# The gated network's Hadamard input made for three of four graphs inside the cross attention, with GpSimd doing the butterflies

## The chip, the cores and the metric

One core of one Trainium2 chip runs the whole program as one launch. The metric is the device time of that core in microseconds (us). Engine names: PE is TensorE, DVE is VectorE, ACT is ScalarE, POOL is GpSimd, SP is SyncE, which here only issues DMAs.

## The reference, cut to what matters

The residual stream x has 4 graphs of 512 rows of 512 numbers. Four layers add to it; the last two are the ones of this case.

```python
x = x + _L1_xattn_ref(_layernorm(x), ctx_512, Wq, w_kc_q, w_kc_kv, W_qr, W_kr, Wo)   # 16 heads
x = x + _L1_ffn_ref(_layernorm(x), SU_ug, SU_dp, Wscale_ug, Wscale_dp, W_up, W_gate, W_down)

def _L1_ffn_ref(input, SU_ug, SU_dp, Wscale_ug, Wscale_dp, W_up, W_gate, W_down):
    x = fwht(input * SU_ug) / SCALE          # Walsh-Hadamard transform over the 512 columns
    x_up = x @ W_up.T * (Wscale_ug[:INTER] * SCALE)
    x_gate = x @ W_gate.T * (Wscale_ug[INTER:] * SCALE)
    x = jax.nn.silu(x_gate) * x_up
    x = fwht(x * SU_dp) / SCALE
    return x @ W_down.T * (Wscale_dp * SCALE)
```

Every layer works on a graph by itself, so the gated network's input of graph b is known as soon as the cross attention has made its last addition to graph b.

## The kernel before

Four stages follow each other, each a block with one instruction stream an engine: graph attention, routed network, cross attention (`cross_attention_step`, L1060) and gated network (`gated_ffn_step`, L1631). Engines meet between blocks. x stays in SBUF (`x_res`, 16 tiles of 128 rows).

**Cross attention.** All streams walk the same steps j from -10 to 134. A step has two tiles of scores (128 query rows by 512 keys), 128 steps in all, 32 (`GRAPH`) a graph. In step j PE does in this order: the scores of the step's two tiles (L1282, 4 matmuls), a quarter of a later head pair's query projection (L1300, 3 matmuls; none in the last steps of a graph), a side job if the step has one, the transposes of the two tiles of step j - 1 (L1341, 8), one output tile (L1356, 6) and half of a head's latent product (L1369, 6). DVE takes the maximum (L1508), ACT the exponential (L1419), DVE the reciprocal of the sum (L1513), POOL multiplies the tile by it (L1269), and PE transposes it one step later. A transposed tile is copied out in two parts, high by ACT (L1452) and low by DVE (L1559); such a pair of fp32r parts stands for one fp32 number in three matmuls (`PRODUCTS`). Side jobs share one PSUM bank, `side_ps`: the keys of a head pair (L1312), the transposed normalized input `y` (L1317, from `x_y_row`, which DVE makes at L1503 one step earlier), values, and in the first graph the folded weights (L1323 and L1328, the latter one full fp32 matmul). Side u may start only when DVE has emptied side u - 1 (`side_low`). At step 22 of a graph POOL also turns the next graph's context (three operations, L1256 to L1259, `rope`), and at step 24 it splits it (L1251, `flat`). After a graph's last addition DVE takes its row statistics (L1579), in steps 8 to 11 of the next graph.

**Gated network.** Weights are taken in 16 chunks g of 128 hidden units. For each graph b: `up_gate` (L1773, 24 matmuls of 512 columns), SiLU on ACT (L1845), the product on DVE (L1924), its split on ACT and POOL (L1849, L1722), `down` (L1784, 12 matmuls) and the addition to `x_res` on DVE (L1931). PE runs `up_gate` of a graph before `down` of the one before. Ahead of chunk 0, each graph's input must be made: DVE normalizes (`normed`, L1892, 4 tiles), PE transposes (`turns`, L1745, 16), ACT copies with the signs (L1831), DVE does the butterflies over the four column blocks (`butterflies`, L1902 and L1903: two steps, each an add and a subtract of 1024 numbers a row), PE multiplies by a 128x128 Hadamard matrix (`mix`, L1756, 4 fp32 matmuls), and ACT and DVE split the result (L1837, L1910). The order written out in the PE stream is:

```python
turns(0); mix(0); turns(1)
for b in range(B):
    up_gate(0, 0, b, first=True)
    if b + 1 < B: mix(b + 1)
    if b + 2 < B: turns(b + 2)
    if b: down(0, 0, b - 1)
```

At the end SP stores each graph in one DMA of 1 MB (L1704) after its last addition.

## Time and profile before

| what | us |
|---|---|
| median of 3 runs | 2057.66 |
| lowest, highest | 2055.04, 2058.46 |
| the profiled execution, its own time | 2057.53 |
| its span, first to last instruction | 2055.7 |
| PE busy in the span | 1868.2 (91%) |
| DVE, ACT, POOL busy | 1330.2, 990.8, 825.7 |

Times below are from the start of the span. The cross attention's last vector operation ends at 1433.31 us, and the first matmul of the gated network's second chunk, from which on its loop is regular, starts at 1519.32 us. A busy PE is pipelined work: where rows are read for PE's pace, the distance between starts counts.

### The profile page before, as it was taken

Reading aid. Unit: us, or ns where it says so; the run is one execution under the profiler, and the core shown is the slowest. Engines: PE = TensorE matmul, PEld = TensorE weight load, DVE = VectorE, ACT = ScalarE, POOL = GpSimd, SP = SyncE. Lnnn points to the kernel's source line nnn. Section 1 sums busy time; section 2 is a strip of 40 time slices with the busy share of each in tenths; the row PEclk is TensorE's granted clock in tenths of the full one; section 3 lists DMA queues with packets and bytes.
Section 4 is the critical chain, followed back from the end, with each engine's and each line's share of the span. In section 5 each row is a group of like instructions: output and inputs, shape, how many; then the busy total and the mean of one; then the engine's idle time right before and its main releaser. Section 6 shows DMA issues by size and latency. Waiting matters only on the chain. (4 is left out here: it accounts for less than half of the span.)

```text
span 2055.7 us, 25217 instructions
## 1 busy us (share of the span) xinstructions
PE 1868.2 (91%) x8708; PEld 1344.3 (65%) x8708; DVE 1330.2 (65%) x2719; ACT 990.8 (48%) x2087; POOL 825.7 (40%) x553
## 2 busy tenths in 40 slices
...
GB/s 182 109 50 92 52 91 60 86 54 200 164 0 165 140 174 177 141 153 146 162 133 165 153 137 160 142 125 54 33 16 17 30 16 31 16 31 16 31 0 82
DMA packets 83053, 194.56 MB, mean 95 GB/s; under 512 B 9456, under 2 KB 35312, under 8 KB 77168
## 3 DMA queue, kind: packets, MB, share of 16 engines
...
## 5 line engine op out<-in xcount | busy, mean ns | idle before, releaser
L1269 POOL TENSOR_SCALAR x_expo<-x_expo,x_rsums 128x512 f32<-128x512 f32 x256 | 400.0, 1570 | 348.3 <-DVE x_rsums L1513 347.4
L1419 ACT ACTIVATE x_expo<-x_score_ps,x_neg_max 128x512 f32<-128x512 f32 x256 | 176.3, 689 | 208.6 <-DVE x_neg_max L1508 208.5
L1722 POOL TENSOR_TENSOR f_z_low<-f_z,f_z_high 128x512 fp32r<-128x512 f32 x64 | 83.2, 1299 | 455.9 <-ACT f_z_high L1849 455.9
L1924 DVE SCALAR_TENSOR_TENSOR f_z<-f_up_ps,f_scale_now,f_silu 128x512 f32<-128x512 f32 x64 | 48.0, 750 | 303.5 <-PE f_up_ps L1773 295.1
L376 PEld LDWEIGHTS g_turn_ps<-ident,g_expo 128*128 128x128 f32 x1024 | 116.6, 145 | 159.3 <-DVE g_probs_t L583 122.2
L1559 DVE TENSOR_TENSOR x_probs_low<-x_turn_ps,x_probs_high 128x512 fp32r<-128x512 f32 x256 | 176.5, 689 | 62.8 <-ACT x_probs_high L1452 62.1
L474 ACT ACTIVATE g_expo<-g_expo,g_neg_max 128x512 f32<-128x512 f32 x256 | 182.8, 714 | 48.8 <-DVE g_neg_max L642 48.5
L376 PE MATMUL g_turn_ps<-ident,g_expo 128*128 128x128 f32 x1024 | 166.2, 290 | 32.7 <-DVE g_probs_t L583 29.4
L1356 PE MATMUL x_out_ps<-x_o_now,x_latent_high 128*128 128x512 f32 x512 | 191.8, 415 | 4.3 <-DVE x_res L1573 2.3
L1508 DVE TENSOR_REDUCE x_neg_max<-x_score_ps 128x1 f32<-128x512 f32 x256 | 169.8, 685 | 39.0 <-PE x_score_ps L1282 37.3
L1931 DVE TENSOR_TENSOR x_res<-x_res,f_down_ps 128x512 f32<-128x512 f32 x256 | 171.9, 684 | 29.5 <-PE f_down_ps L1784 28.8
L583 DVE COPY g_probs_t<-g_turn_ps 128x512 f32<-128x512 f32 x256 | 174.5, 682 | 25.1 <-PE g_turn_ps L376 23.7
L642 DVE CUSTOM_DVE_ANT_0 g_expo<-g_relu_ps,g_mask 128x512 f32<-128x512 f32 x256 | 174.1, 680 | 7.4 <-ACT g_relu_ps L468 5.9
L468 ACT ACTIVATE g_relu_ps<-g_neigh,g_self_cols 128x512 f32<-128x512 f32 x256 | 172.6, 674 | 5.2 <-DMA g_neigh<-score_rows 5.2
L1845 ACT ACTIVATE f_silu<-f_gate_ps,f_scale_now 128x512 f32<-128x512 f32 x64 | 44.1, 689 | 248.4 <-PE f_gate_ps L1773 248.4
L1452 ACT ACTIVATE x_probs_high<-x_turn_ps 128x512 fp32r<-128x512 f32 x256 | 153.2, 598 | 7.4 <-PE x_turn_ps L1341 2.6
L1282 PE MATMUL x_score_ps<-x_k_stack,x_q_stack 128*128 128x512 f32 x512 | 141.6, 398 | 1.6 <-ACT x_expo L1419 1.6
L389 PE MATMUL g_out_ps<-g_probs_t,g_feat 128*64 128x512 f32 x512 | 140.3, 628 | 0.0
L1341 PEld LDWEIGHTS x_turn_ps<-ident,x_expo 128*128 128x128 f32 x1024 | 120.7, 142 | 24.3 <-issue 9.1
L1341 PE MATMUL x_turn_ps<-ident,x_expo 128*128 128x128 f32 x1024 | 134.8, 275 | 0.5 <-POOL x_expo L1269 0.4
L1849 ACT ACTIVATE f_z_high<-f_z 128x512 fp32r<-128x512 f32 x64 | 40.4, 632 | 178.9 <-DVE f_z L1924 178.9
L1784 PE MATMUL f_down_ps<-f_w_low,f_z_high 128*128 128x512 f32 x256 | 108.1, 422 | 19.0 <-DVE x_res L1931 12.9
...
## 6 DMA issues: line engine op xcount, KB each, us to landing
x_k_stack<-x_k_made SPq DMA_DIRECT2D x128, 256.0 KB, 5.0
x_o_now<-o_split SPq DMA_DIRECT2D x24, 1024.0 KB, 5.2
...
x_q_stack<-x_q_made SPq DMA_DIRECT2D x128, 128.0 KB, 2.3
...
o_split<-x_o_now SPq DMA_DIRECT2D x8, 1024.0 KB, 7.7
f_raw<-in_up_gate SPq DMA_DIRECT2D x16, 512.0 KB, 3.8
...
```

The source lines that it names most:

```text
L376: last = pe.transpose(turn_ps[i % 2][:, c * P:(c + 1) * P], expo[:, i % NE, c * P:(c + 1) * P], ident[:, :])
L468: act.activation(relu_ps[i % 2][:, :], neigh[:, head % NR, :], ACT.Prelu, bias=self_cols[:, segment % 2, t, head % GH:head % GH + 1], alph ...
L474: act.activation(expo[:, n % NE, :], expo[:, n % NE, :], ACT.Exp, bias=neg_max[:, n % 8:n % 8 + 1], scale=-1.0, accum_out=sums[:, n // PT ...
L583: dve.tensor_copy(probs_t[:, pair % 2, a, :, t * P:(t + 1) * P], turn_ps[i % 2][:, :].rearrange("p (k n) -> p k n", k=NT)).then_inc(turn_f ...
L642: dve.tensor_tensor_reduce(expo[:, i % NE, :], relu_ps[i % 2][:, :], mask[:, SEGMENTS[segment][1] % 2, i % NT, :], -1.0, BIG, ALU.add, ALU ...
L1269: pool.tensor_scalar(expo[:, n % NE, :], expo[:, n % NE, :], rsums[:, n % 8:n % 8 + 1], None, ALU.mult).then_inc(probs_ready, 1)
L1341: last = pe.transpose(turn_ps[n % 2][:, c * P:(c + 1) * P], expo[:, n % NE, c * P:(c + 1) * P], ident[:, :])
L1356: last = pe.matmul(out_ps[:, :], latent_split[v][:, (2 * m + a) % LS, t * P:(t + 1) * P], o_now[:, m % 2, w, a, :], start=(a == 0 and n == 0),
L1419: act.activation(expo[:, n % NE, :], score_ps[n % 2][:, :], ACT.Exp, bias=neg_max[:, n % 8:n % 8 + 1], accum_out=sums[:, n % 8:n % 8 + 1]) ...
L1508: dve.tensor_reduce(neg_max[:, n % 8:n % 8 + 1], score_ps[n % 2][:, :], AX.X, ALU.max, negate=True).then_inc(max_ready, 1)
L1559: dve.tensor_tensor(probs_split[LOW][:, head % 2, :, at], turn_ps[n % 2][:, :].rearrange("p (k n) -> p k n", k=NT), probs_split[HIGH][:, h ...
L1931: dve.tensor_tensor(x_res[:, b * NT + t, :], x_res[:, b * NT + t, :], down_ps[t % 2][:, :], ALU.add).then_inc(down_free, 1)
```

## The change

Three graphs' inputs (0, 1 and 2) are made inside the cross attention, while the next graph's steps run; graph 3's is still made in the gated network, but with chunk 0 of the other graphs around it. During graph b + 1, for b = 0, 1, 2:

- steps 12 to 14: DVE aggregates graph b's statistics (`variances`, 4 tiles) and takes the reciprocal; ACT takes the square root at step 13 (`root`), ahead of that step's exponentials;
- steps 15, 16, 18, 19: DVE makes a normalized row tile `f_row` as the last thing in the step; steps 16, 17, 19, 20: PE transposes it as a side job "next turn" (4 transposes), and DVE empties it with the signs multiplied in; ACT has no part in this side;
- steps 21 to 28: POOL does one of eight butterfly operations (`next_butterfly`, 128x512) after the step's two scalings;
- steps 29, 31 and steps 0, 1 of the following graph: side job "next mix", one fp32 Hadamard matmul each, copied out by ACT (high) and DVE (low).

Graph 2's result stays in SBUF. Those of graphs 0 and 1 are stored to DRAM (2 DMAs of 1 MB each a graph, SP, at step 3 of the graph after) and loaded back (4 MB) at step 124 into room that the cross attention has finished with; a class `SharedRoom` places these tensors. Chunk 0's weights are loaded at step 122, and split by ACT in steps 126 to 128 and by POOL in steps 128 to 130. In the gated network the first work of PE is `up_gate` of graph 0, and the DMAs of the matrix and the signs have gone to the cross attention's start. The final stores are of half graphs (512 KB).

```diff
+class SharedRoom:
+
+    WCOLS = 2 * KD * P + D
+
+    def __init__(self, nc, sem):
+        F32R = mybir.dt.float32r
+        self.at = self.START = 159136
+        end = lambda shape: self.at + 4 * math.prod(shape[1:])
+
+        def place(name, shape, dt=F32, over=None):
+            where = self.at if over is None else over
+            if over is None:
+                self.at = end(shape)
+            return nc.alloc_sbuf_tensor_at(name, shape, dt, offset=where)
+
+        self.y_split = [place("x_y_high", [P, KD, N], F32R), place("x_y_low", [P, KD, N], F32R)]
+        self.made = place("x_made", [P, 4, N], F32R)
...
+        self.turned, self.half = place("f_turned", [P, KD, N], F32, turned), place("f_half", [P, KD, N], F32, half)
+        self.mixed = [[self.y_split[0], self.made, place("f_mixed_high2", [P, KD, N], F32R, half)],
+                      [self.y_split[1], made_low, place("f_mixed_low2", [P, KD, N], F32R, turned)]]
...
+            TURN_STEPS, MIX_STEPS = (16, 17, 19, 20), (29, 31, 32, 33)
+
+            def next_turn_step(b, t):
+                return GRAPH * (b + 1) + TURN_STEPS[t]
+
+            def next_mix_step(b, c):
+                return GRAPH * (b + 1) + MIX_STEPS[c]
...
+                           + [(next_turn_step(b, t), 5, "next turn", b, t) for b in range(B - 1) for t in range(NT)]
+                           + [(next_mix_step(b, c), 6, "next mix", b, c) for b in range(B - 1) for c in range(KD)])
             side_of = {side[2:]: u for u, side in enumerate(sides)}
+            highs_until = list(itertools.accumulate(int(side[2] != "next turn") for side in sides))
...
+                def store_mixed(b):
+                    sp.wait_ge(side_low, side_of["next mix", b, KD - 1] + 1)
+                    for part in (HIGH, LOW):
+                        sp.dma_start(d["mixed"][:, b, part], shared.mixed[part][B - 2][:, :, :].bitcast(F32)
+                                     ).then_inc(mix_stored, 16)
+
+                def load_next_weights():
+                    sp.wait_ge(rope_step, 3 * B)
+                    sp.dma_start(shared.raw[:, 0:2 * KD * P], d["up_gate"][:, 0, :]).then_inc(shared.raw_loaded[0], 16)
+                    sp.dma_start(shared.raw[:, 2 * KD * P:WCOLS], d["down"][:, 0, :]).then_inc(shared.raw_loaded[0], 16)
+
+                def load_mixed(b):
+                    sp.wait_ge(query_filled, PAIRS)
+                    sp.wait_ge(side_filled, side_of["keys", PAIRS - 1, 0] + 1)
+                    for moved in k_moved + q_moved:
+                        sp.wait_ge(moved, 64 * (PAIRS // 2))
+                    sp.wait_ge(mix_stored, 32 * (B - 2))
+                    for part in (HIGH, LOW):
+                        sp.dma_start(shared.mixed[part][b][:, :, :].bitcast(F32), d["mixed"][:, b, part]
+                                     ).then_inc(shared.mix_loaded, 16)
...
+                    for b in range(B - 2):
+                        if j == next_mix_step(b, KD - 1) + 2:
+                            store_mixed(b)
+                    if j == STEPS - 6:
+                        load_next_weights()
+                    if j == STEPS - 4:
+                        load_mixed(0)
+                        load_mixed(1)
...
+                def next_butterfly(b, i):
+                    first, second = ((0, 1), (2, 3), (0, 2), (1, 3))[i // 2]
+                    source, target = (shared.turned, shared.half) if i < 4 else (shared.half, shared.turned)
+                    if i == 0:
+                        pool.wait_ge(side_low, side_of["next turn", b, NT - 1] + 1)
+                    if i == 4:
+                        pool.wait_ge(shared.mix_step, 8 * b + 4)
+                    pool.tensor_tensor(target[:, (first, second)[i % 2], :], source[:, first, :], source[:, second, :],
+                                       (ALU.add, ALU.subtract)[i % 2]).then_inc(shared.mix_step, 1)
...
                         pool.wait_ge(rsum_ready, n + 1)
                         pool.tensor_scalar(expo[:, n % NE, :], expo[:, n % NE, :], rsums[:, n % 8:n % 8 + 1], None,
                                            ALU.mult).then_inc(probs_ready, 1)
+                    if GRAPH <= j < B * GRAPH and 21 <= j % GRAPH < 29:
+                        next_butterfly(j // GRAPH - 1, j % GRAPH - 21)
+                    if STEPS <= j < STEPS + 3:
+                        next_weights_low(j - STEPS)
...
+                    elif kind == "next turn":
+                        pe.wait_ge(shared.rows_ready, at * NT + t + 1)
+                        for c in range(KD):
+                            last = pe.transpose(side_ps[:, c * P:(c + 1) * P], f_row[:, c * P:(c + 1) * P], ident[:, :])
+                    elif kind == "next mix":
+                        if at == 0 and t == 0:
+                            pe.wait_ge(shared.small_loaded, 32)
+                        pe.wait_ge(shared.mix_step, 8 * at + 8)
+                        last = pe.matmul(side_ps[:, :], shared.hadamard[:, :], shared.turned[:, t, :],
+                                         start=True, stop=True)
...
+                def next_weights_high(n):
+                    cols = slice(n * N, (n + 1) * N)
+                    act.wait_ge(shared.raw_loaded[0], 32)
+                    act.wait_ge(side_filled, side_of["keys", PAIRS - 1, 0] + 1)
+                    act.activation(shared.split[HIGH][:, cols], shared.raw[:, cols], ACT.Copy).then_inc(shared.w_high, 1)
...
+                    if j % GRAPH == 13 and 1 <= j // GRAPH < B:
+                        root(j // GRAPH + 1, slice(NT * (j // GRAPH - 1), NT * (j // GRAPH)))
...
+                def next_turn(u, b, t):
+                    dve.wait_ge(side_filled, u + 1)
+                    if b and t == 0:
+                        dve.wait_ge(mix_stored, 32 * b)
+                    if b == 0 and t == 0:
+                        dve.wait_ge(shared.small_loaded, 32)
+                    dve.tensor_tensor(shared.turned[:, :, t * P:(t + 1) * P],
+                                      side_ps[:, :].rearrange("p (c n) -> p c n", c=KD),
+                                      shared.su_up[:, :].unsqueeze(2).to_broadcast([P, KD, P]), ALU.mult
+                                      ).then_inc(side_low, 1)
...
+                def next_row(b, t):
+                    if t:
+                        dve.wait_ge(side_filled, side_of["next turn", b, t - 1] + 1)
+                    elif b:
+                        dve.wait_ge(side_filled, side_of["next turn", b - 1, NT - 1] + 1)
+                    tile = b * NT + t
+                    dve.tensor_scalar(f_row[:, :], x_res[:, tile, :], mean_var[:, tile, 0:1], rstd[:, tile:tile + 1],
+                                      ALU.subtract, ALU.mult).then_inc(shared.rows_ready, 1)
...
+                    b, at = j // GRAPH - 1, j % GRAPH
+                    if 0 <= b < B - 1:
+                        graph = slice(b * NT, (b + 1) * NT)
+                        if at == 12:
+                            variances(b + 2, graph)
+                        if at == 14:
+                            inverse_roots(b + 2, graph)
+                        if at + 1 in TURN_STEPS:
+                            next_row(b, TURN_STEPS.index(at + 1))
...
             for b in range(B):
-
-                sp.wait_ge(down_free, ((KF - 1) * B + b + 1) * NT + 2)
-                sp.dma_start(out_v[b], x_res[:, b * NT:(b + 1) * NT, :]).then_inc(stored, 16)
-            sp.wait_ge(stored, 16 * B)
+                for half in range(2):
+                    tiles = slice(2 * half, 2 * half + 2)
+                    sp.wait_ge(down_free, ((KF - 1) * B + b) * NT + 2 * half + 2 + 2)
+                    sp.dma_start(out_v[b][:, tiles], x_res[:, b * NT + 2 * half:b * NT + 2 * half + 2, :]
+                                 ).then_inc(stored, 16)
...
             pe.sem_inc(down_filled, 2 * NT)
-            pe.wait_ge(small_loaded, 64)
-            turns(0)
+            up_gate(0, 0, 0, first=True)
+            up_gate(0, 0, 1, first=True)
+            down(0, 0, 0)
+            turns()
+            up_gate(0, 0, 2, first=True)
             mix(0)
-            turns(1)
-            for b in range(B):
-                up_gate(0, 0, b, first=True)
-                if b + 1 < B:
-                    mix(b + 1)
-                if b + 2 < B:
-                    turns(b + 2)
-                if b:
-                    down(0, 0, b - 1)
+            mix(1)
+            down(0, 0, 1)
+            mix(2)
+            mix(3)
+            down(0, 0, 2)
+            up_gate(0, 0, 3, first=True)
 
...
-            normed(0)
-            butterflies(0)
-            normed(1)
-            mixed_lows(0)
-            butterflies(1)
-            for b in range(B):
-                if b + 2 < B:
-                    normed(b + 2)
-                if b + 1 < B:
-                    mixed_lows(b + 1)
-                hidden(0, 0, b)
-                if b + 2 < B:
-                    butterflies(b + 2)
-                if b:
-                    update(0, b - 1)
+            normed()
+            hidden(0, 0, 0)
+            hidden(0, 0, 1)
+            update(0, 0)
+            butterflies()
+            hidden(0, 0, 2)
+            mixed_lows((0, 1))
+            update(0, 1)
+            mixed_lows((2, 3))
+            update(0, 2)
+            hidden(0, 0, 3)
```

What this does to the streams at three places, before and after. POOL in the cross attention, graph 1, from step 21 (`x_expo` is the scaling, `x_kv_now` and `x_swapped` the rope, `x_kv_flat` the flat; the long x60 run covers the steps ahead and behind). Before:

```order
L1269 TENSOR_SCALAR x_expo<-x_expo,x_rsums 128x512 x60
L1256 TENSOR_TENSOR x_kv_now<-x_kv_now,x_cos_t 128x512
L1257 TENSOR_TENSOR x_swapped<-x_swapped,x_sin_t 128x512
L1259 TENSOR_TENSOR x_kv_now<-x_kv_now,x_swapped 128x512
L1269 TENSOR_SCALAR x_expo<-x_expo,x_rsums 128x512 x4
L1251 TENSOR_TENSOR x_kv_flat_low<-x_kv_now,x_kv_flat_high 128x512
```

and with the change:

```order
L1355 TENSOR_TENSOR f_half<-f_turned 128x512
L1343 TENSOR_TENSOR x_kv_now<-x_kv_now,x_cos_t 128x512
L1344 TENSOR_TENSOR x_swapped<-x_swapped,x_sin_t 128x512
L1346 TENSOR_TENSOR x_kv_now<-x_kv_now,x_swapped 128x512
L1375 TENSOR_SCALAR x_expo<-x_expo,x_rsums 128x512 x2
L1355 TENSOR_TENSOR f_half<-f_turned 128x512
L1375 TENSOR_SCALAR x_expo<-x_expo,x_rsums 128x512 x2
L1355 TENSOR_TENSOR f_half<-f_turned 128x512
L1338 TENSOR_TENSOR x_kv_flat_6740<-x_kv_now,x_kv_flat_6739 128x512
L1375 TENSOR_SCALAR x_expo<-x_expo,x_rsums 128x512 x2
```

A butterfly now stands between each two pairs of scalings, and the first one stands ahead of the rope.

DVE in the cross attention, graph 1, from the middle of step 15 to the start of step 17. Before:

```order
L1559 TENSOR_TENSOR x_probs_low<-x_turn_ps,x_probs_high 128x4x128
L1573 TENSOR_TENSOR x_res<-x_res,x_out_ps 128x512
L1508 TENSOR_REDUCE x_neg_max<-x_score_ps 128x1 x2
L1513 RECIPROCAL x_rsums<-x_sums 128x1
L1559 TENSOR_TENSOR x_probs_low<-x_turn_ps,x_probs_high 128x4x128
L1513 RECIPROCAL x_rsums<-x_sums 128x1
L1559 TENSOR_TENSOR x_probs_low<-x_turn_ps,x_probs_high 128x4x128
L1613 TENSOR_TENSOR x_q_made<-x_query_ps,x_q_made 128x512
L1573 TENSOR_TENSOR x_res<-x_res,x_out_ps 128x512
```

and with the change (`f_row` is the normalized row, `f_turned` the signed transpose):

```order
L1734 TENSOR_TENSOR x_res<-x_res,x_out_ps 128x512
L1697 TENSOR_SCALAR f_row<-x_res,x_mean_var,x_rstd 128x512
L1641 TENSOR_REDUCE x_neg_max<-x_score_ps 128x1 x2
L1646 RECIPROCAL x_rsums<-x_sums 128x1
L1654 TENSOR_TENSOR f_turned<-x_side_ps,f_su_up 128x4x128
L1720 TENSOR_TENSOR x_probs_low<-x_turn_ps,x_probs_high 128x4x128
L1646 RECIPROCAL x_rsums<-x_sums 128x1
L1720 TENSOR_TENSOR x_probs_low<-x_turn_ps,x_probs_high 128x4x128
L1774 TENSOR_TENSOR x_made<-x_query_ps,x_made 128x512
L1734 TENSOR_TENSOR x_res<-x_res,x_out_ps 128x512
L1697 TENSOR_SCALAR f_row<-x_res,x_mean_var,x_rstd 128x512
```

The row is made ahead of the next step's first maximum, and the emptying of the side bank ahead of the two low parts.

ACT at the start of the gated network. Before:

```order
L68 ACTIVATE f_std<-f_std 128x16
L1831 ACTIVATE f_y_t<-f_turn_ps,f_su_up 128x512 x4
L1826 ACTIVATE f_w_high<-f_raw 128x512 x3
L1837 ACTIVATE f_mixed_high<-f_turn_ps 128x512 x4
L1831 ACTIVATE f_y_t<-f_turn_ps,f_su_up 128x512 x4
L1837 ACTIVATE f_mixed_high<-f_turn_ps 128x512 x4
L1831 ACTIVATE f_y_t<-f_turn_ps,f_su_up 128x512 x4
L1845 ACT_TABLE_LOAD
L1845 ACTIVATE f_silu<-f_gate_ps,f_scale_now 128x512
```

and with the change, after the square root, its last rows ahead of chunk 1:

```order
L2018 ACTIVATE f_silu<-f_gate_ps,f_scale_now 128x512
L2022 ACTIVATE f_z_high<-f_z 128x512
L2004 ACTIVATE f_y_t<-f_turn_ps,f_su_up 128x512 x4
L2018 ACTIVATE f_silu<-f_gate_ps,f_scale_now 128x512
L2022 ACTIVATE f_z_high<-f_z 128x512
L2010 ACTIVATE f_mixed_high<-f_turn_ps 128x512 x2
L1999 ACTIVATE f_w_high<-f_raw 128x512 x3
L2010 ACTIVATE f_mixed_high<-f_turn_ps 128x512 x2
```

Only one graph's turn and mix is left, and it stands behind two SiLUs.

## Rows read from the trace of the kernel before

**Rows 1.** Windows: cross attention from its second graph, passage, regular chunks; core's busy time.

```profile
core 0: us, PE busy (x) PEld busy (x) DVE busy (x) ACT busy (x) POOL busy (x), PEclk, DMA share, GB/s
863.00:1433.30 570.30, 562.54 (x2845) 462.50 (x2843) 434.57 (x840) 312.09 (x711) 320.55 (x207) 1.00 0.50 141
1433.30:1519.30 86.00, 55.71 (x192) 34.01 (x193) 50.58 (x79) 29.86 (x47) 10.71 (x7) 0.82 0.09 29
```

**Rows 2.** Timeline, PE, passage: start, us, engine, line, operation, count, idle before.

```profile
1438.88 3.52 PE L1745 MATMUL f_turn_ps<-ident,f_y 128*128 128x128 f32 x16 [7.02 <-DVE f_y L1892]
1450.08 6.43 PE L1756 MATMUL f_turn_ps<-f_y_t,f_hadamard 128*128 128x512 f32 x8 [7.68 <-DVE f_y_t L1903]
...
1468.13 1.98 PE L1756 MATMUL f_turn_ps<-f_y_t,f_hadamard 128*128 128x512 f32 x4 [0.57 <-DVE f_mixed_low L1910]
1470.76 2.86 PE L1745 MATMUL f_turn_ps<-ident,f_y 128*128 128x128 f32 x16 [0.65 <-DVE f_mixed_low L1910]
1482.99 4.62 PE L1756 MATMUL f_turn_ps<-f_y_t,f_hadamard 128*128 128x512 f32 x6 [3.91 <-DVE f_y_t L1903]
...
1501.23 0.80 PE L1784 MATMUL f_down_ps<-f_w_low,f_z_high 128*128 128x512 f32 x1 [7.21 <-DVE x_res L1931]
...
1510.74 1.88 PE L1756 MATMUL f_turn_ps<-f_y_t,f_hadamard 128*128 128x512 f32 x4
```

**Rows 3.** Chain of waits, the first regular graph-chunk: start, us, what.

```profile
1519.48 2.72 PE f_gate_ps L1773 x12
1522.20 2.73 PE f_up_ps L1773 x12
...
1528.08 2.73 PE f_gate_ps L1773 x12
```

**Rows 4.** Timeline, PE, cross attention: step starts, with an fp32 side and with y sides.

```profile
881.94 1.09 PE L1282 MATMUL x_score_ps<-x_k_stack,x_q_stack 128*128 128x512 f32 x4
883.56 1.02 PE L1328 MATMUL x_side_ps<-x_wo_t,x_kckv 128*128 128x512 f32 x2
...
888.09 1.09 PE L1282 MATMUL x_score_ps<-x_k_stack,x_q_stack 128*128 128x512 f32 x4
...
1026.13 1.09 PE L1282 MATMUL x_score_ps<-x_k_stack,x_q_stack 128*128 128x512 f32 x4
1027.31 0.63 PE L1317 MATMUL x_side_ps<-ident,x_y_row 128*128 128x128 f32 x4
...
1246.26 1.08 PE L1282 MATMUL x_score_ps<-x_k_stack,x_q_stack 128*128 128x512 f32 x4
...
1251.55 1.08 PE L1282 MATMUL x_score_ps<-x_k_stack,x_q_stack 128*128 128x512 f32 x4
```

**Rows 5.** Timeline, POOL, graph 1 steps 21 to 25, around rope and flat.

```profile
1003.80 1.29 POOL L1256 TENSOR_TENSOR x_kv_now<-x_kv_now,x_cos_t 128x512 f32<-128x512 f32 x1
...
1007.68 3.10 POOL L1269 TENSOR_SCALAR x_expo<-x_expo,x_rsums 128x512 f32<-128x512 f32 x2
1012.02 3.11 POOL L1269 TENSOR_SCALAR x_expo<-x_expo,x_rsums 128x512 f32<-128x512 f32 x2 [1.24 <-DVE x_rsums L1513]
...
1024.40 3.22 POOL L1269 TENSOR_SCALAR x_expo<-x_expo,x_rsums 128x512 f32<-128x512 f32 x2 [1.96 <-DVE x_rsums L1513]
```

**Rows 6.** Timeline, PE, graph 1 steps 23 and 24: transposes that take POOL's tiles.

```profile
1010.92 1.04 PE L1341 MATMUL x_turn_ps<-ident,x_expo 128*128 128x128 f32 x8
...
1016.67 1.04 PE L1341 MATMUL x_turn_ps<-ident,x_expo 128*128 128x128 f32 x8
```

**Rows 7.** Timeline, ACT, graph 0 step 14: the square root among the exponentials.

```profile
758.92 1.28 ACT L1400 ACT_TABLE_LOAD   x1
760.21 0.21 ACT L1400 ACTIVATE x_std<-x_std 128x12 f32<-128x12 f32 x1
760.44 1.28 ACT L1419 ACT_TABLE_LOAD   x1
761.74 0.69 ACT L1419 ACTIVATE x_expo<-x_score_ps,x_neg_max 128x512 f32<-128x512 f32 x1
```

**Rows 8.** Lines L1902, L1503: count, ns min/median/max.

```profile
L1902 DVE TENSOR_TENSOR f_y_t<-f_half_t x4: 1225/1226/2166, 1445.7 to 1498.1; 128x1024 f32<-128x1024 f32 x4
L1503 DVE TENSOR_SCALAR x_y_row<-x_res,x_mean_var,x_rstd x16: 535/540/1497, 632.1 to 1211.0; 128x512 f32<-128x512 f32 x16
```

**Rows 9.** DMA issues by line: KB each, median us to landing.

```profile
x_o_now<-o_split SPq DMA_DIRECT2D x24, 1024.0 KB, 5.2
...
o_split<-x_o_now SPq DMA_DIRECT2D x8, 1024.0 KB, 7.7
f_raw<-in_up_gate SPq DMA_DIRECT2D x16, 512.0 KB, 3.8
```

**Rows 10.** Tile x_res at the end of the kernel.

```profile
DMA to landing us min/median/max: 4.2/4.3/4.8
```

252 lines of the change are left out of this document (152 added, 100 removed).

## The prediction

> **What bounds the kernel now.** I read the windows first, because a share over the whole span hides the stages. In the cross attention from its second graph on, PE is busy for 562.5 of 570.3 us at full clock; in the 86.0 us passage into the gated network it is busy for 55.7, at a mean granted clock of 0.82 [rows 1]. So the kernel is PE-bound on both sides of a passage that is not. The timeline of PE shows what the passage waits for: 7.0 us for the first normalized rows, 7.7 and 3.9 us for butterflies on DVE, 7.2 us for an addition to `x_res` that is queued on DVE behind butterflies [rows 2]. The reader is to see that these waits are DVE's, that PE's own work there is four turns, four mixes, four `up_gate` and three `down`, and that behind a long idle time PE runs slower: eight Hadamard rows take 6.43 us at 1450.08, where four take 1.88 us at 1510.74 [rows 2].
>
> **What a step of the cross attention can take in.** Its steps are PE's own work with nothing between: 5.29 us from one step's scores to the next (1246.26 to 1251.55). A step with a full fp32 side matmul takes 6.15 us (881.94 to 888.09), 0.86 more, just what half of the 1.88 us pair is paced at [rows 2, 4]. So nothing put on PE there is free. What is put on POOL and ACT may be, up to their slack.
>
> **The sum, part by part, against the profiled execution (2057.53 us; the median of the runs, 2057.66, is the same within 0.01%).**
>
> 1. The passage without the change takes 86.0 us from DVE's last operation of the cross attention (1433.3) to chunk 1's first matmul (1519.3) [rows 1]. With the change PE's work in it is: four `up_gate` at 2.72 + 2.73 = 5.45, 21.8 us; three `down` at 8.60 - 5.45 = 3.15 (1519.48 to 1528.08 is a whole graph-chunk), 9.5 us, with the regular wait for DVE in it [rows 3]; one turn, 2.9 us; four mixes at 0.86, 3.4 us [rows 2]. That is 37.6 us. To it I add 0.6 us between the blocks; 1.5 us for waits where `down` of graph 1 and the mixes meet DVE's additions and low parts (like the 0.57 and 0.65 us of rows 2, and one wait of an addition behind a low part); and 1.5 us for the clock. The rest is covered: DVE's normalization of graph 3 and the scales run under the first `up_gate` (5.45 us), the butterflies (four at 1.22 [rows 8], 4.9 us) under the third. Without this cover the 4.9 us would stand on the path. The sum is 41.2 us, so the passage gives back 44.8 us. Bounds: 48 if nothing waits and the clock stays (86.0 - 38.2), 41 if PE begins at half clock as at 1501.23 and waits as often as now between mixes.
>
> 2. The clock term: PE's last idle time ahead of the passage shrinks from 7.0 us [rows 2] to some 2 us, but the tail of the cross attention is thin too. Eight Hadamard rows cost 6.43 us at the low clock against 3.8 at the full one, so a bad start costs 2.6 us and none costs 0; I take 1.5.
>
> 3. Cross attention, PE: 12 turns of four transposes. A step with the same transposes as `y` side took 5.31 us (1026.13 to 1031.44 is that step and its follower's start), with no query in it; a plain step without its 0.69 us of query is 4.60 (three matmuls of the 24 that take 5.45 us). So 0.7 us with DVE's lateness in it; the 16 transposes of 2.86 us give 0.45 to 0.7 of pure pace [rows 2, 4]. I take 0.6 for each: 7.2 us. Twelve mixes at 0.86: 10.3 us. Together 17.5 us, bounds 15.7 (0.45 a turn) and 21 (1.0 a turn, `f_row` being made at the very end of a DVE step, ahead of the next maximum).
>
> 4. POOL. A butterfly step of 128x512 is a two-input operation like the rope's, 1.29 us. Between the second scaling of a step and the first of the next POOL waits 1.96 us for DVE, 1.24 in the step behind the rope [rows 5]. So a butterfly fits in most steps. Not at the rope: POOL's two scalings of step 22 end at 1010.78, and PE takes the tiles at 1010.92, 0.14 us later [rows 5, 6]. The butterfly of step 21 stands ahead of the rope and moves that end by 1.29 us; PE's second tile is due some 0.45 us after the first (four transposes), so PE waits 0.7 us. Two of the three graphs have a rope in that place: 1.4 us. At step 24 POOL waits for ACT's part of the flat anyway, and graph 3's steps without a query (4.6 us) leave just enough. Bounds 0 and 5.
>
> 5. ACT's square root needs two table loads, 1.28 + 0.21 + 1.28 us [rows 7]. In step 14 of graph 0 they delay the exponential by under a microsecond, and the next step's scores start on time. Here the root stands in an odd step, where the copy of a finished latent follows it, and its variance is made just before, at the end of DVE's step 12. I work out 0.7 us of PE's waiting for each of three: 2.1 us, between 0 and 4.
>
> 6. DMA. 2 MB stored twice beside 141 GB/s of other traffic and 4 MB loaded from step 124 on: at 5.2 us a MB [rows 9] 21 us, issued eleven steps of 4.6 us or less ahead of the end, and chunk 0's weights (3.8 us) ahead of them. The output weights' last load is issued three steps later and needed at step 131. Nothing on the path; 0, at worst 5.
>
> 7. The last store is 512 KB, not 1 MB. From issue to landing 4.3 us [rows 10] for the whole, 3.8 us for a load of 512 KB [rows 9]: between 0.5 and 2 less, I take 1.0.
>
> Sum: -44.8 + 17.5 + 1.4 + 2.1 - 1.0 = -24.8 us. 2057.5 - 24.8 = 2032.7 us.
>
> **A rule against the change.** The row first: the same DVE butterfly takes 1.226 us, but 2.166 us at worst, in a stretch in which POOL splits weights; a `y` row tile takes 0.540 us in the median, beside POOL's scalings, and up to 1.497 [rows 8]. Page "SBUF — State Buffer" of the Trainium skill, section "Who interferes with whom", says that VectorE and GpSimd hold one pair of ports exclusively, for a whole instruction, when VectorE is in a two-port mode or reads two inputs from SBUF. By that rule the `y` rows of steps 23 to 26, eight in graphs 1 and 2, could each stand still for a butterfly; the median of 0.540 speaks against its biting often, the maximum for its biting at times.
>
> **The rivals.**
>
> *A: DVE comes late in the steps with new work.* Each `y` row beside a butterfly waits for it (8 x 1.29 = 10.3 us, and PE's `y` transposes wait for the row), or the rows at the end of DVE's steps cost their full upper bound. For it: a turn step gives DVE two more operations of about 0.6 us in a step of 5.7 us, while graph-1 `y` steps already let PE idle. Against it: the median above, and the 1.5 us that tiles are ready ahead of their use (under D). Time: 2032.7 + 10.3 = 2043.0 us.
>
> *B: nothing in the cross attention waits.* PE's pace alone is added (15.7 instead of 21.0 us), and the clock stays: 2032.7 - 5.3 - 1.5 = 2025.9 us. For it: the steps with sides as they now are show no idle time on PE.
>
> *C: the loads are late, and chunk 0 waits all the same.* The gated network's first matmul waits for all four 1 MB loads. If SP reaches them only when the last output tiles are being made, 15 of their 21 us stand in the passage: 2032.7 + 15 = 2047.7 us. Against it: what SP waits for there is done by step 121.
>
> *D, the other side: POOL becomes the bound.* Its place is steps 21 to 28 of three graphs, its price a whole butterfly in front of a scaling that PE waits for: 24 x 1.29 = 31.0 us instead of the 1.4 of item 4. Time: 2032.7 + 31.0 - 1.4 = 2062.3 us, slower than before. In a step without rope the second scaled tile is done at 1015.13 and taken at 1017.1 [rows 5, 6]; less the 0.45 us of a side in between, that is 1.5 us in hand. D decides as soon as a butterfly takes longer than POOL's pause of 1.96 us and this together, so at 3.4 us; 1.29 by the rope's rows, 2.2 if it suffered what DVE's suffered, speak against it.
>
> **How the numbers follow.** Forecast 58%, B 10%, A 21%, C 6%, D 5%. The predicted time is the forecast's, 2032.7 us. The forecast's own bounds (items 1 to 7 set not all to one side) are about 2027 to 2038; the range takes in B and A as well, 2025 to 2043; what lies outside is C and D and the far end of A. A measurement of this kernel can tell about 0.2% (4.1 us) from no change: faster means under 2053.5. Forecast, A, B and C lie there, D above 2061.8: faster 0.93, same 0.03, slower 0.04 (D's price can also come in part).
>
> **What would show it.** In the profile after: the passage from the last cross attention operation to chunk 1's first matmul at 41 us, with the idle time before a Hadamard row under 1 us; steps of 6.15 us with a mix and about 5.9 with a turn; butterflies of 1.29 us each; after step 22 of graphs 1 and 2 a wait of PE for POOL of 0.7 us; waits of PE behind the three roots; the first matmuls of the gated network at half clock or not. It would be wrong if PE's waits for POOL sum to over 5 us in the cross attention, if the `y` rows grow, if the passage is above 45 us, or if the first `up_gate` waits for a DMA.

## The result, and the profile after

The changed kernel takes 2025.54 us (median of 4 runs, 2023.77 to 2029.19), the kernel before beside it 2057.36 us: a ratio of 0.9849, 95% interval [0.9831, 0.9867]. In the second comparison (e1_after_again, below) the ratio is 0.9856 [0.9841, 0.9871]. So the change is worth 30 to 32 us, where 24.8 us were forecast. The time lies inside the range of 2025 to 2043 us, but only 0.5 us above its lower end, and that is in part luck: the sum behind the forecast has one term that was 8.6 us too small, and it lacks another of 5.3 us the other way.

The two profiled executions, cut into stages at the same events (us):

| stage | before | after | difference | forecast |
|---|---|---|---|---|
| cross attention, first scores to the scores of step 127 | 737.14 | 758.30 | +21.2 | +21.0 with the next row |
| from there to its last operation on DVE | 27.27 | 28.56 | +1.3 | |
| passage, up to the gated network's second chunk | 94.60 | 40.99 | -53.6 | -44.8 |
| the regular chunks | 523.16 | 528.45 | +5.3 | 0 |
| last addition to the landing of the last store | 4.27 | 2.79 | -1.5 | -1.0 |

What runs ahead of the first scores took 1.0 us less in this execution, and the change does not touch it.

4.8 of the 21.2 us do not come with every execution. The steps 3, 15 and 27 of the first graph, where nothing is added, are 1.6 us longer each in this one (2029.19 us, the longest of the four); e1_after_again, the same kernel, has none of the three longer. With 16.4 us in place of the 21.2 the table gives -32.1 us.

**The passage.** First the windows of the kernel before once more, now with the passage up to 1527.9, then those of the changed kernel: passage, regular chunks, cross attention from the same step on.

```profile
1433.30:1527.90 94.60, 64.17 (x228) 40.66 (x229) 53.95 (x84) 31.18 (x49) 15.67 (x10) 0.84 0.11 34
1527.90:2051.10 523.20, 512.10 (x2173) 401.35 (x2171) 206.00 (x321) 101.15 (x162) 130.06 (x102) 1.00 0.08 25
```

```profile
core 0: us, PE busy (x) PEld busy (x) DVE busy (x) ACT busy (x) POOL busy (x), PEclk, DMA share, GB/s
1454.70:1495.70 41.00, 38.61 (x156) 28.87 (x157) 20.40 (x36) 13.80 (x21) 7.66 (x6) 0.96 0.19 59
1495.70:2024.20 528.50, 519.16 (x2173) 400.63 (x2171) 207.08 (x320) 101.79 (x163) 131.70 (x103) 1.00 0.08 25
884.00:1454.70 570.70, 561.11 (x2832) 458.02 (x2830) 442.11 (x870) 317.22 (x712) 346.24 (x228) 1.00 0.51 151
```

The reader is to see that both passages end where PE has 2173 matmul records left. PE's busy time in the passage goes from 64.2 of 94.6 us to 38.6 of 41.0. The forecast's windows [rows 1] ended at 1519.3 instead, and there lies its largest error (below). Chunk 0 has one `up_gate` for each graph, and the first rows of three of them stand ahead of 1519.3 in the kernel before:

```profile
1459.77 0.48 PE L1773 MATMUL f_gate_ps<-f_mixed_low,f_w_high 128*128 128x512 f32 x1
1473.38 0.48 PE L1773 MATMUL f_gate_ps<-f_mixed_low,f_w_high 128*128 128x512 f32 x1
1503.95 0.63 PE L1773 MATMUL f_gate_ps<-f_mixed_low,f_w_high 128*128 128x512 f32 x1
```

The next one, at 1519.3, is therefore the fourth graph's, and the second chunk's first matmul is the one behind it, at 1527.9. The sentence under "Time and profile before" that puts it at 1519.32 has the same error.

The gated network's first matmuls, timeline of PE after:

```profile
1455.33 0.47 PE L1946 MATMUL f_gate_ps<-x_y_low,f_w_high 128*128 128x512 f32 x1 [2.07 <-ACTq L2024]
...
1456.55 0.44 PE L1946 MATMUL f_gate_ps<-x_y_high,f_w_high 128*128 128x512 f32 x1
1456.78 0.63 PE L1946 MATMUL f_gate_ps<-x_y_low,f_w_high 128*128 128x512 f32 x1
1457.21 0.63 PE L1946 MATMUL f_gate_ps<-x_y_high,f_w_low 128*128 128x512 f32 x1
```

They start 0.6 us after DVE's last operation at 1454.71, and wait for no load. From the seventh on, eight are 0.42 to 0.43 us apart in place of 0.227: the granted clock is 0.50 from 1457.2 to 1459.9, the lower of its two levels (1.2 in place of 2.4 GHz), which costs 1.6 us in all, and 1.00 from 1460 on. [rows 2] had the same at a larger price.

**Where POOL is late.** Timeline of POOL in steps 21 to 23 of graph 1, and of PE in step 23:

```profile
1006.29 3.11 POOL L1375 TENSOR_SCALAR x_expo<-x_expo,x_rsums 128x512 f32<-128x512 f32 x2 [2.63 <-DVE x_rsums L1646]
1009.37 1.29 POOL L1355 TENSOR_TENSOR f_half<-f_turned 128x512 f32<-128x512 f32 x1
1010.62 1.29 POOL L1343 TENSOR_TENSOR x_kv_now<-x_kv_now,x_cos_t 128x512 f32<-128x512 f32 x1
1011.87 1.30 POOL L1344 TENSOR_TENSOR x_swapped<-x_swapped,x_sin_t 128x512 f32<-128x512 f32 x1
1013.24 1.30 POOL L1346 TENSOR_TENSOR x_kv_now<-x_kv_now,x_swapped 128x512 f32<-128x512 f32 x1
1014.51 3.11 POOL L1375 TENSOR_SCALAR x_expo<-x_expo,x_rsums 128x512 f32<-128x512 f32 x2
```

```profile
1016.50 0.60 PE L1461 MATMUL x_turn_ps<-ident,x_expo 128*128 128x128 f32 x4
1017.68 0.66 PE L1461 MATMUL x_turn_ps<-ident,x_expo 128*128 128x128 f32 x4 [0.58 <-POOL x_expo L1375]
```

The butterfly (L1355) stands ahead of the rope, POOL runs from it to 1017.6 without a pause, and PE's second tile is 0.58 us late; the step is 0.80 us longer than before. The same happens in graph 2. The other place is step 29 of the last graph made here, timelines of POOL and of PE:

```profile
1412.43 3.11 POOL L1375 TENSOR_SCALAR x_expo<-x_expo,x_rsums 128x512 f32<-128x512 f32 x2 [0.31 <-DVE x_rsums L1646]
1415.51 1.27 POOL L1355 TENSOR_TENSOR f_turned<-f_half 128x512 f32<-128x512 f32 x1
```

```profile
1414.59 1.08 PE L1392 MATMUL x_score_ps<-x_k_stack,x_q_stack 128*128 128x512 f32 x4
1416.92 1.10 PE L1448 MATMUL x_side_ps<-f_turned,f_hadamard 128*128 128x512 f32 x2 [1.25 <-POOL f_turned L1355]
```

POOL's pause ahead of the scalings is down to 0.31 us there (1.24 to 1.96 in [rows 5]), since these steps have no query and take PE 4.6 us; the eighth butterfly ends at 1416.8, and the first mix, which needs it, waits 1.25 us.

**Where ACT is not late.** Timeline of ACT, the root in step 13 of graph 1 (answers to [rows 7]):

```profile
957.24 1.28 ACT L1520 ACT_TABLE_LOAD   x1
959.18 0.20 ACT L1520 ACTIVATE x_std<-x_std 128x4 f32<-128x4 f32 x1 [0.66 <-DVE x_std L1709]
959.29 0.58 ACT L1582 ACTIVATE x_latent_high<-x_latent_ps 128x512 fp32r<-128x512 f32 x1
959.89 1.28 ACT L1539 ACT_TABLE_LOAD   x1
961.19 0.69 ACT L1539 ACTIVATE x_expo<-x_score_ps,x_neg_max 128x512 f32<-128x512 f32 x1
```

The first table load runs while ACT waits for the variance anyway. The second does stand ahead of the exponentials, but PE does not come to wait for them: steps 13 and 14 of all three graphs have their length of before within 0.01 us.

**The regular chunks.** Chain of waits in an odd chunk after, the start of graph 1 and of graph 3 (start, us, what):

```profile
1714.50 2.81 PE f_gate_ps L1946 x12
1717.31 2.83 PE f_up_ps L1946 x12
```

```profile
1732.05 2.74 PE f_gate_ps L1946 x12
1734.80 2.73 PE f_up_ps L1946 x12
```

Before, the graph-chunks of the regular chunks had 2.72 to 2.74 us for each half, as the two of [rows 3]. Now graphs 0 to 2 of the odd chunks take 0.15 to 0.18 us more, and graph 3 of the even ones 0.13 to 0.14: those whose weights and whose mixed input do not lie in the same stretch of SBUF (the shared room from byte 159136 of a partition on, or the stack below it). `down` keeps its 1.66 us for six, and DVE's pieces between are the same. These graph-chunks sum to 4.6 of the 5.3 us; most of the rest are 0.02 to 0.04 us each in graphs 0 and 1 of the even chunks, which no run here explains.

### The profile page after: what moved, and what is told of

Its sections match the earlier page's. It is cut to its first block and busy times, and to the rows that moved or that the text cites. A ratio compares the mean times of both kernels' runs of the same rounds, so it can differ in the third digit from the quotient of the medians.

```text
span 2027.4 us, 25287 instructions
## 1 busy us (share of the span) xinstructions
PE 1866.6 (92%) x8708; PEld 1342.1 (66%) x8708; DVE 1319.0 (65%) x2725; ACT 989.6 (49%) x2084; POOL 854.9 (42%) x577
## 5 line engine op out<-in xcount | busy, mean ns | idle before, releaser
L1641 DVE TENSOR_REDUCE x_neg_max<-x_score_ps 128x1 f32<-128x512 f32 x256 | 169.6, 684 | 33.4 <-PE x_score_ps L1392 32.1
```

## The experiments

| run | median us | ratio to before, 95% |
|---|---|---|
| e1_after_again | 2028.49 | 0.9856 [0.9841, 0.9871] |
| e2_room_64 | 2023.52 | 0.9827 [0.9813, 0.9840] |
| e3_before_w32 | 2069.17 | 1.0050 [1.0038, 1.0063] |
| e4_schedule | 2023.64 | 0.9833 [0.9816, 0.9850] |
| e5_room_2048 | 2020.62 | 0.9813 [0.9799, 0.9828] |
| e6_butterflies_dve | 2028.18 | 0.9848 [0.9833, 0.9863] |
| e7_pool_twice | 2034.53 | 0.9887 [0.9870, 0.9903] |
| e8_thin_sides | 2015.16 | 0.9785 [0.9771, 0.9800] |
| e9_best | 2008.49 | 0.9759 [0.9744, 0.9773] |
| e10_best_filled | 2005.62 | 0.9746 [0.9731, 0.9760] |
| e11_late_loads | 2038.07 | 0.9908 [0.9887, 0.9930] |
| e12_room_256 | 2020.88 | 0.9816 [0.9801, 0.9831] |

Where a few us are at stake I compare stages and steps of the profiles, e1_after_again being the measure of the changed kernel.

### What varies by itself

> The changed kernel once more, so that the other runs of this call stand beside it, and so that its profile shows what varies by itself. The profile after had three things that no part of the change explains: the steps 3, 15 and 27 of the cross attention's first graph 1.6 us longer each (4.8 us), and 5.3 us more in the regular chunks of the gated network. Theory V (they vary from execution to execution): the three steps are back at their length of before in this profile, and the time is near 2024 us. Theory P (they come with the changed program, by where its tensors lie or by when its transfers run): both stand here again, within 0.3 us.

The three steps are back at their length of before; the regular chunks again take 528.64 us. So the two halves have different causes: the first varies (e4_schedule has two such steps, 19 and 27), the second comes with the program. What makes a step of the first graph 1.6 us longer at times was not looked for. Nor is it shown that the change has no part in it: seven of the twelve profiles of kernels with the change have such steps, neither of the two without it has one.

### The pace of the matmuls

e2_room_64 moves the shared room as shown, e5_room_2048 to 158976 and e12_room_256 to 158720; e3_before_w32 moves the weights in the kernel before:

```
-        self.at = self.START = 159136
+        self.at = self.START = 159104
```

```
+        pad = sb("f_pad", [P, 8])
         raw = sb("f_raw", [P, 2, WCOLS])
```

> The shared room of the tensors that both blocks use begins 32 bytes lower, at byte 159104 of each partition in place of 159136, so that its tensors begin on multiples of 64 bytes as those of the stack do; nothing else is changed. Theory P64 (a matmul of the gated network is slower where its weights and its moving tensor differ in their place modulo 64 bytes): the regular chunks give back the 5.3 us, 0.2335 us from one matmul to the next becomes 0.227 everywhere, the ratio to the changed kernel is 0.9975. Rival R (it is the distance: weights and moving tensor in two far regions of the memory, or the new stretch itself): nothing changes, under 0.5 us. Rival V (chance of one execution): nothing changes in the regular chunks against the run beside it.

> The kernel before with 32 unused bytes ahead of the gated network's weights, so that all of them begin 32 bytes off a multiple of 64 while the mixed input does not. Theory P64: all 64 graph-chunks of the gated network now have the slow pace, 0.0065 us for each of 24 matmuls of an up_gate, 0.16 us a graph-chunk, so 9 to 10 us more than the kernel before (ratio 1.005). Rival R (distance between regions): no tensor moved by more than 32 bytes, so nothing changes, under 1 us.

e3 is 10.2 us slower than before, 8.3 of them in the regular chunks; all up_gates have the slow pace. Chain of waits in e3, then in e2 (an odd chunk's graph 1) and in e5 (the same):

```profile
1713.53 2.80 PE f_gate_ps L1774 x12
1716.33 2.81 PE f_up_ps L1774 x12
```

```profile
1706.54 2.80 PE f_gate_ps L1946 x12
1709.34 2.81 PE f_up_ps L1946 x12
```

```profile
1714.19 2.72 PE f_gate_ps L1946 x12
1716.91 2.73 PE f_up_ps L1946 x12
```

So 32 unused bytes cost some 0.14 us a graph-chunk, and a large distance between the operands is not needed for it. But e2 gave back only 1.3 of the 5.3 us: the place modulo 64 is not the rule either. (Its median is 5 us lower than e1's; 1.3 us are the chunks', 1.6 us the clock's at their start, the rest varies.)

> The shared room begins at byte 158976 of each partition, 160 bytes lower than in the changed kernel, so that its tensors and those of the gated network's stack have the same place modulo 2048 bytes (1280), as all of them had in the kernel before (1984). Modulo 64 alone was not the rule: with the room moved by 32 bytes the pace of the mixed pairs stayed slow (up_gate 5.59 us where pairs of one region take 5.46), while the kernel before with its weights moved by 32 bytes became slow in all pairs (5.60). Theory P2048 (a pair is slow where weights and moving tensor differ in their place modulo some power of two between 128 and 2048): all up_gates take 5.46 us again, the regular chunks give back 4 to 5.3 us. Rival R (the distance of the two regions counts as well): odd chunks' graphs 0 to 2 stay at 5.59 to 5.62 us, as with the move by 32 bytes.

> The room at byte 158720: 256 bytes lower than in e5_room_2048, so the place modulo 256 is that of the stack, modulo 512 not. P256 (256 is enough): all up_gates at 5.45 us as there. P512 or more: those whose weights and moving tensor lie in different regions take 5.5 to 5.6 us again, the regular chunks 3 to 5 us more than in e5_room_2048.

In e5 and in e12 every up_gate takes 5.44 to 5.46 us (24 of the distances between its starts), and the regular chunks 522.4 and 522.9 us, 6 us less than e1. Offsets between weights and moving tensor of 32, 128 and 160 bytes modulo 256 gave 5.60, 5.59 and 5.62 us; an offset of 0 modulo 256 gave 5.45 in both runs, though in e12 it was 256 modulo 512. No other offset was tried, so that 0 is the only fast one is not shown.

### POOL's part

e4_schedule is a table in place of the eight steps in a row:

```
-                    if GRAPH <= j < B * GRAPH and 21 <= j % GRAPH < 29:
-                        next_butterfly(j // GRAPH - 1, j % GRAPH - 21)
+                    if GRAPH <= j < B * GRAPH:
+                        plan = (21, 22, 23, 24, 25, 25, 26, 27) if j >= (B - 1) * GRAPH else (22, 23, 24, 25, 26, 26, 27, 28)
...
```

> The changed kernel with another table for GpSimd's butterflies: in the first two graphs made there they stand in steps 22 to 28 (none in step 21, ahead of the rope, two in step 26), in the third in steps 21 to 27 (two in step 25), so that the last is done a step before its first mix. Theory (PE waited 0.80 us twice because the butterfly of step 21 pushed the rope and the scalings of step 22 back, and 1.25 us once because the last butterfly of the third graph came late): the lengths of these three steps fall by 0.8, 0.8 and 1.25 us, 2.9 us in all (ratio to the changed kernel 0.9986). Rival D in part (POOL has no room for two butterflies in one step): the step behind each double is longer, by up to 1.3 us minus the 1.5 us in hand, so 0 to 1 us each, and eats the gain up to 3 us.

Step 23 of graphs 1 and 2 falls from 6.10 to 5.30 us, step 29 of graph 3 from 6.93 to 5.47; step 27 there grows from 4.92 to 5.53, paid for the double of step 25. 2.4 us less in these four steps: the three waits go as the theory has it, and 0.6 us comes back.

e7_pool_twice puts one more addition behind each butterfly:

```
...
+                        pool.tensor_tensor(spare[:, :], source[:, first, :], source[:, second, :], ALU.add
+                                           ).then_inc(spare_step, 1)
```

> Each of POOL's 24 butterflies is followed by one addition of the same shape into an unused tile, so POOL's part is 2.6 us a step in place of 1.3. Rival D of the prediction, its threshold tested: Theory D3.4 (a step has 1.96 us of pause and 1.5 us in hand, so only over 3.4 us costs): PE waits 2 x 1.29 us more behind the rope and up to 1.3 us more at the last butterfly of graph 3, 3.9 us in all. Theory S (the 1.5 us in hand are there once, not in each step: two scalings of 1.57 us and 2.6 us make 5.7 us, over the 5.3 us of a step): each graph pays also 8 x 0.45 us less the 1.5 us, so 2 us, and in graph 3, whose last steps take 4.6 us, 5 us; with the 3.9 us above 10 to 14 us over the changed kernel (ratio to it 1.005 to 1.007).

Timeline of POOL, graph 1 steps 24 and 25, and PE's waits from graph 1 on (us in total, times, longest):

```profile
1024.34 3.12 POOL L1382 TENSOR_SCALAR x_expo<-x_expo,x_rsums 128x512 f32<-128x512 f32 x2
1027.41 1.29 POOL L1356 TENSOR_TENSOR f_half<-f_turned 128x512 f32<-128x512 f32 x1
1028.65 1.34 POOL L1362 TENSOR_TENSOR x_spare<-f_turned 128x512 f32<-128x512 f32 x1
1029.95 3.13 POOL L1382 TENSOR_SCALAR x_expo<-x_expo,x_rsums 128x512 f32<-128x512 f32 x2
```

```profile
PE x_turn_ps L1468 <- POOL x_expo L1382: 8.4, 13, 0.9
PE x_side_ps L1455 <- POOL f_turned L1356: 2.5, 1, 2.5
```

POOL has no pause, and the steps take its 5.61 us (1024.34 to 1029.95). The steps of the cross attention sum to 8.7 us more than e1's: 1.3 at each rope, 1.3 in the steps behind it in each of two graphs, 3.6 in graph 3. The 3.9 us of the threshold of 3.4 us are refuted; theory S has the mechanism, but its 10 to 14 us are too dear, and the median rises by only 6.0 us (2034.53 against e1's 2028.49).

e6_butterflies_dve has the same 24 operations at the ends of DVE's steps.

> The 24 butterflies by DVE at the ends of its steps 21 to 28, in place of POOL; all else as in the changed kernel. POOL's part was taken to be nearly free. Theory (DVE has no room): in steps 21 to 28 of graph 1 DVE is busy for 34.5 of 44.5 us, 1.2 us of idle time a step, and a butterfly takes 1.23 us, so every such step becomes DVE's, and PE waits for it: 0.3 to 0.8 us a step, 7 to 19 us in all over the changed kernel, less 2.9 us for the waits behind POOL that go. Rival (idle time is enough, as the average says): the waits behind POOL go and nothing comes, 2.9 us faster than the changed kernel. Rival E (DVE's exclusive port costs the scalings of POOL as much again): 30 us more.

The butterfly on DVE:

```profile
L1732 DVE TENSOR_TENSOR f_half<-f_turned x12: 678/686/1161, 1001.8 to 1392.4; 128x512 f32<-128x512 f32 x12
L1732 DVE TENSOR_TENSOR f_turned<-f_half x12: 684/685/686, 1027.4 to 1412.4; 128x512 f32<-128x512 f32 x12
```

I had taken 1.23 us from [rows 8], but those rows are of 128x1024, twice the elements: it is 0.69 us. Against e1 the steps sum to 3.4 us more: 2.4 us in steps 25 to 27 of each of graphs 1 and 2, where DVE also makes `y` rows (PE waits 5.0 us for them), 0.25 in graph 3, less the 0.8 us at each rope. So POOL in place of DVE is worth about 3.4 us of the change, not the 7 to 19 less 2.9 that I expected; of rival E's 30 us nothing came. The butterflies were not tried at other places in DVE's steps. In time the two kernels cannot be told apart (0.9848 against 0.9849 and 0.9856).

### TensorE's part

e8_thin_sides leaves three of four transposes out of each turn and three quarters of the columns out of each mix:

> TensorE's part of the 24 added side tasks cut to one transpose of 128 columns in place of four and to a Hadamard matmul of 128 columns in place of 512; the output is then wrong in what the first three graphs add, all waits and the work of the other engines stay. Theory (each step of the cross attention is PE's own work with nothing between, so it pays PE's pace alone): a turn step is 3 x 0.109 = 0.33 us shorter (12 of them, 3.9 us), a mix step 0.64 us (7.7 us), 11.6 us less than the changed kernel (ratio 0.9943). Rival (DVE or ACT come late in the steps with new work and set their length): less than half of it comes back, under 6 us, and PE shows waits for DVE in these steps instead.

Turn steps fall from 5.75 to 5.41 us, mix steps from 6.16 to 5.52, and the last stretch up to DVE's last operation is at its 27.3 us of before: 4.0 + 9 x 0.635 + 1.3 = 11.0 us, where 11.6 were expected. What PE is relieved of comes back whole, so these steps are PE's own work. Timeline of PE after, the first two turn steps:

```profile
974.61 1.09 PE L1392 MATMUL x_score_ps<-x_k_stack,x_q_stack 128*128 128x512 f32 x4
976.23 0.60 PE L1443 MATMUL x_side_ps<-ident,f_row 128*128 128x128 f32 x4
976.67 1.04 PE L1461 MATMUL x_turn_ps<-ident,x_expo 128*128 128x128 f32 x8
980.35 1.09 PE L1392 MATMUL x_score_ps<-x_k_stack,x_q_stack 128*128 128x512 f32 x4
```

The transposes hold PE from 976.23 to 976.67, 0.44 us, and that is what the step of 5.74 us has over its 5.30 of before.

### Late loads

e11_late_loads lets SP wait for the last output tile ahead of `load_mixed`:

```
-                    if j == STEPS - 4:
-                        load_mixed(0)
-                        load_mixed(1)
...
+                sp.wait_ge(out_filled, NT * PAIRS)
+                load_mixed(0)
+                load_mixed(1)
```

> The changed kernel with the four loads of the mixed inputs (4 MB) issued only when TensorE has finished the last output tile of the cross attention, 1453.3 us in the profile after, in place of 1404.4. Rival C of the prediction, priced: there the loads took 14.0 us from the first issue to the last landing, so the first up_gate starts at about 1467.5 instead of 1455.3, 12.2 us later, TensorE starts then at half clock, and the kernel takes 12 to 14 us more than the changed one. Rival (SP's queue has other loads at that time, the gated network's second weights, and they are in the way): 15 us and more. Rival (the loads were hidden only in part already): less than 12.

```profile
1463.71 0.80 PE L1946 MATMUL f_gate_ps<-x_y_low,f_w_high 128*128 128x512 f32 x1 [12.91 <-DMA f_mixed_low<-mixed]
```

The first up_gate waits 12.91 us in place of 2.07; the passage is 10.9 us longer than e1's (51.92), and the kernel about 10 us. The cause of the wait is as expected, its size under the 12 to 14 us: the four loads took 12.8 us from the first issue at 1450.8 to the last landing, in place of 14.0. The number is the third rival's (less than 12), its reason is not: in the changed kernel the last load lands at 1418.4, 37 us ahead of its use. Rival C's price was 15.

### A version that beats both

e9_best joins e5's room, a better table (graph 3's double in step 22) and one more move:

```
-            neg_max, sums, rsums = sb("x_neg_max", [P, 8]), sb("x_sums", [P, 8]), sb("x_rsums", [P, 8])
             probs_split = [sb("x_probs_high", [P, 2, NT, N], F32R), sb("x_probs_low", [P, 2, NT, N], F32R)]
             latent_split = [sb("x_latent_high", [P, LS, N], F32R), sb("x_latent_low", [P, LS, N], F32R)]
+            neg_max, sums, rsums = sb("x_neg_max", [P, 8]), sb("x_sums", [P, 8]), sb("x_rsums", [P, 8])
```

> Three edits together, each in its own stretch: the room at byte 158976 as in e5_room_2048; the three small tensors of sums and maxima behind the latents, so that every large tensor of the cross attention has the place 1280 modulo 2048; the butterflies in steps 22 to 28 of the first two graphs (two in step 26) and 21 to 27 of the third (two in step 22). Gated network: all up_gates at 5.45 us, 5.2 us less than the changed kernel. Butterflies: 2.9 us less, and without the 0.6 us that the double of step 25 cost a later step in e4_schedule. Cross attention's pace: Theory P2048 for all pairs: the latents' 768 matmuls (0.234 us apart now) and the outputs' 768 (0.232) come to 0.228, up to 7 us less. Rival (0.232 to 0.234 comes from the other engines, which use the memory at the same time): nothing more than the 8.7 us above. So ratio to the changed kernel 0.9957 by the rival and 0.992 by P2048.

2008.49 us, ratio 0.9759: 20 us under e1. Against e1's profile the chunks are 5.9 us shorter; steps 23 and 29 give 3.0 us beside the pace; all other steps of the cross attention together, without the first graph's steps 3, 7, 15, 19 and 27, whose length varies, are 9.9 us shorter, and that is pace: a plain step takes 5.20 us in place of 5.30. More than the latents and outputs came back. Timeline of PE in the same mix step, e5 and then e9, scores to the query behind them:

```profile
1242.89 1.08 PE L1392 MATMUL x_score_ps<-x_k_stack,x_q_stack 128*128 128x512 f32 x4
1243.82 0.39 PE L1410 MATMUL x_query_ps<-x_y_low,x_w_now 128*128 128x512 f32 x1
```

```profile
1242.44 1.07 PE L1395 MATMUL x_score_ps<-x_k_stack,x_q_stack 128*128 128x512 f32 x4
1243.35 0.39 PE L1413 MATMUL x_query_ps<-x_y_low,x_w_now 128*128 128x512 f32 x1
```

Four scores take 0.93 us in the one and 0.91 in the other, 0.229, 0.233 and 0.236 us between their starts against 0.227. Yet `k_stack` and `q_stack` had the same place modulo 256 in both. So the offset of a matmul's own two tensors is not the whole rule; what of its neighbours or of the other engines' accesses slows it stays open. With every large tensor of the two blocks at one place the slow pace is nearly gone.

e10_best_filled adds to e9:

```
+                pe.wait_ge(exp_done, TILES)
+                for n in range(12):
+                    pe.transpose(score_ps[0][:, 0:P], ident[:, :], ident[:, :])
```

> As e9_best, and TensorE transposes the identity 12 times into an unused bank behind its last output tile, 1.3 us of its 2.07 us of idle time ahead of the gated network's first matmul. In four of six profiles up to now these first matmuls ran at half clock (7 to 8 of them 0.427 us apart in place of 0.227, 1.6 us), in the others not, though the idle time was the same 2.07 us. Theory: the shorter idle time keeps the clock, the half-clock stretch does not appear, and the median is 0 to 1.6 us lower than e9_best. Rival: the stretch comes by chance of the moment whatever stands ahead of it, and nothing changes.

```profile
1437.02 1.47 PE L1512 MATMUL x_score_ps<-ident 128*128 128x128 f32 x12
1439.28 0.47 PE L1952 MATMUL f_gate_ps<-x_y_low,f_w_high 128*128 128x512 f32 x1 [0.79 <-ACTq L2030]
```

The half-clock stretch does not appear (the granted clock is 1.00 from 1438.6 to 1449.6; e9 has 0.84 from 1437.4 to 1448.4), and the median is 2.9 us lower, but the intervals of the two ratios overlap. Of the ten profiles with 2.07 us of idle time there, six had the stretch (four of eight up to e8, not four of six as the expectation counts). One profile without it proves nothing; whether the filling helps stays open.

## The prediction, point by point

The forecast was -24.8 us, the profiles give -32.1 without the three steps that vary, and the medians -31.8. That the time is inside the range owes something to luck: the range reaches down to 2025 only to take in rival B, the forecast's own bounds ended at about 2027, and without the unforeseen 5.3 us the time would be near 2020; e5, which lacks them, took 2020.62. By its items:

1. **Passage: the step that failed.** "86.0 us from DVE's last operation of the cross attention (1433.3) to chunk 1's first matmul (1519.3)". The matmul at 1519.48 is not chunk 1's. It is the fourth graph's up_gate in chunk 0; chunk 1 starts one graph-chunk later, at 1527.91, and the passage is 94.6 us. The other side of the subtraction, 41.2 us, counted all four up_gates and was met to 0.2 us (40.99, with PE idle for 2.4 of them). So the gain was 53.6, not 44.8. [rows 3] alone cannot show it, since every graph-chunk looks alike there; counting the up_gates from the block's start does, and so does counting matmuls to the end (2173 are left in both kernels).
2. **Clock.** 1.5 us taken, 1.6 measured in this profile, none in four others of the same start.
3. **Cross attention, PE.** Turns 12 x 0.44 = 5.3 us, not 7.2: the lower bound, since DVE was never late for them. Mixes: nine inside the steps at 0.86 (7.8), three in the last stretch, which has waits of its own and grows by only 1.3; 9.1 in place of 10.3. The mechanism was right (e8). The item's upper bound is added up wrongly: with 1.0 us a turn it is 12 + 10.3 = 22.3 us, not 21.
4. **POOL.** 0.80 us at each of two ropes against 0.7. Missed: 1.45 us in step 29 of graph 3. "Graph 3's steps without a query leave just enough" was wrong by one wait: the row of the eighth butterfly ends 1.25 us after PE wants it.
5. **ACT root.** 2.1 us taken, none came. The table load ahead of the root lies in time in which ACT waits for the variance, which the estimate left out; what is left of the delay stays within what PE has in hand.
6. **DMA.** 0, as measured: the loads are issued at 1404.4, 51 us ahead of their use.
7. **Last store.** -1.5 in place of -1.0; its median from issue to landing is the 2.8 us of the page against 4.3 [rows 10].

Not in the sum at all: the pace of the regular chunks, +5.3 us. The sum held that a matmul costs the same wherever its tensors lie; e3 and e5 show that it does not. The sum of the misses, -8.8 - 1.9 - 1.2 - 2.1 - 0.5 + 0.2 + 1.45 + 5.3 = -7.5 us, is the difference of -32.1 and -24.8 within 0.2.

**The rivals.** A did not come: no `y` row overlaps a butterfly, because a butterfly follows the step's scalings and the row stands beside them. B (2025.9) is closest in time, and its claims on the turns and on the roots hold; its claim that nothing in the cross attention waits does not: PE waits 2.4 us for POOL there, under the 5 us that would have refuted the forecast. That its time is the nearest is luck too, since it has the forecast's passage and lacks the slower chunks. C did not come, and costs 10 us if forced. D did not come, and its threshold, 3.4 us for a butterfly, was wrong: the 1.5 us in hand are there once, so in eight steps in a row the limit is what a step leaves beside two scalings, 5.3 - 3.1 = 2.2 us, and under 1.5 us in the 4.6 us steps of graph 3.

**The rule that was weighed.** Of the 16 `y` rows after, 11 took 0.54 us, three 0.98 to 0.99 beside a scaling, one 0.88 beside the rope and one 1.50 beside the flat's subtraction; none met a butterfly, and before the change the same five were long. In e6, 22 of 24 two-input operations of DVE took 0.69 us, many with a scaling beside them in the records; two that started 0.07 us behind a scaling took 1.16, 0.47 more. The Trainium skill, page "SBUF — State Buffer", section "Who interferes with whom", has the second engine block until the first is finished; of the two at 1.16 us the scaling had 1.5 us to go, and both were done 0.33 us before it ended. The row of 1.50 us comes closer to the rule: it is 0.96 us longer beside a subtraction that had 1.2 us to go. So the waits exist, but those at the scalings are shorter than what was left of the instruction (POOL's records are rough).
